# The mean's program of four engines is written out inside both branches instead of once behind them

## What was changed

The text of the mean is moved into a function `mean_part` on PE, ACT, DVE and POOL, word for word. It is called at the end of the `If` branch and again at the end of the `Else` branch. SP's program stays as it is: its part of the mean still stands once, behind both branches. The diff, cut:

```diff
         def _(pool):
+            def mean_part():
+                points_high(2)
+                pool.wait_ge(s_x1_all, 16 * HT)
+                for t in range(FIRST_BATCH):
...
                 pool.wait_ge(s_kq, 2 * KD * NG)
                 steps(pool, step)
+                mean_part()
             with pool.Else():
...
                 points_high(0)
                 points_high(1)
-            points_high(2)
-            pool.wait_ge(s_x1_all, 16 * HT)
...
+                mean_part()
         def _(pe):
+            def mean_part():
+                pe.wait_ge(s_x1, T)
+                first_chunk(1)
+                pe.wait_ge(s_mx, HT)
+                for n in range(2, FIRST):
+                    first_chunk(n)
+                def mean_tile(t, par):
+                    for q in range(NQ):
+                        mean_chunk(t, par, q, NQ * t + q)
+                mean_tiles(pe, mean_tile)
+
             with pe.If(flag > 0):
...
                 product(step_at(HT - 2), HT, 6)
                 product(step_at(HT - 1), HT, 7)
+                mean_part()
             with pe.Else():
...
                 first_chunk(0)
-            pe.wait_ge(s_x1, T)
-            first_chunk(1)
...
+                mean_part()
         def _(act):
+            def mean_part():
...
+                for n in range(1, 5):
+                    adj_high(n)
+                point_function(0, BATCH_COLS[2])
...
             with act.If(flag > 0):
...
                 product_out(step_at(HT - 2), 6)
                 product_out(step_at(HT - 1), 7)
+                mean_part()
             with act.Else():
...
                 adj_high(0)
...
+                mean_part()
         def _(dve):
+            def mean_part():
+                first_turn(1)
+                first_turn(2)
+                adj_low(1)
+                first_turn(3)
+                adj_low(2)
+                points_low(4)
...
             with dve.If(flag > 0):
...
                 tiles_out(step_at(HT - 1))
+                mean_part()
             with dve.Else():
...
                 adj_low(0)
-            first_turn(1)
-            first_turn(2)
...
+                mean_part()
```

More of the change, by code:

```diff
@@ L554, in points_high @@
                                            ALU.mult).then_inc(s_hi, 1)
+            def mean_part():
+                points_high(2)
+                pool.wait_ge(s_x1_all, 16 * HT)
+                for t in range(FIRST_BATCH):
+                    pool.wait_ge(d_scaled, t + 1)
+                    last = pool.tensor_tensor(res[:, t, 0:D], res[:, t, 0:D], x1_all[:, t, :], ALU.add)
+                    if t % BPC == BPC - 1:
+                        last.then_inc(s_out_first, 1)
             with pool.If(flag > 0):
@@ L955, in _, with function, mean_out, mean_squares @@
             flag = act.value_load(fast[0:1, 0:1], min_val=0, max_val=1)
+            def mean_part():
+                def function(fn, src, dst, squares, cols):
+                    asked()
+                    if src == "squares":
+                        act.activation(roots[:, :, cols], squares[:, :, cols], fn).then_inc(s_fa, 1)
+                    else:
+                        act.activation(v[dst][:, cols], v[src][:, cols], fn).then_inc(s_fa, 1)
+                def mean_out(t, par):
+                    act.wait_ge(d_mm, place_of(t, NQ - 1) + 1)
+                    bank_of_t = first_mean_bank[t] if isinstance(t, int) and t < 4 else mean_bank[par]
+                    act.copy(res[:, t, :], bank_of_t[:, 0:XW]).then_inc(d_nom, 1)
+                def mean_squares(t, odd, ready):
+                    kept = 6 * odd
+                    act.wait_ge(d_r, ready)
+                    act.activation(junk[:, 0], res[:, t, 0:D], ACT.Square, scale=rec[:, bass.ds(t, 1)],
+                                   accum_out=sq2[:, kept:kept + 1])
+                    act.activation(res[:, t, 0:D], res[:, t, 0:D], ACT.Relu, scale=turn[:, bass.ds(t, 1)])
+                    act.drain()
+                    act.activation(junk[:, 1], res[:, t, 0:D], ACT.Square, accum_out=sq2[:, kept + 1:kept + 2])
+                    act.drain()
+                    act.copy(mean_sq[:, 1:3, t], sq2[:, kept:kept + 2])
+                def mean_scaled(t):
+                    act.activation(res[:, t, 0:D], res[:, t, 0:D], ACT.Copy, scale=v[0][:, t:t + 1]).then_inc(d_scaled, 1)
+                for n in range(1, 5):
+                    adj_high(n)
+                point_function(0, BATCH_COLS[2])
+                adj_high(5)
+                point_function(1, BATCH_COLS[2])
+                adj_high(6)
+                adj_high(7)
+                point_function(2, BATCH_COLS[2])
+                for n in range(8, FIRST):
+                    adj_high(n)
+                def mean_tile(t, par):
+                    if is_step(t, T - 4):
+                        act.drain().then_inc(d_sq, 1)
+                    for q in range(NQ):
+                        n = NQ * (t - T + 4) + q if after(t, T - 5) and isinstance(t, int) else -1
+                        if n in FINISH_CHUNKS:
+                            function(*FINISH_FUNCTIONS[FINISH_CHUNKS.index(n)], mean_sq, slice(0, FIRST_BATCH))
+                        if n == 2 * NQ:
+                            act.wait_ge(d_v0, 1)
+                        if n >= 2 * NQ:
+                            n -= 2 * NQ
+                            for t0 in range(FIRST_BATCH * n // (2 * NQ), FIRST_BATCH * (n + 1) // (2 * NQ)):
+                                mean_scaled(t0)
+                        adj_high(NQ * t + q, q)
+                        if is_step(t, 3) and q > 0:
+                            mean_out(q - 1, (q - 1) % 2)
+                        if q in (1, 2) and par == 1 and after(t, 3):
+                            mean_squares(t - 4 + q, q - 1, t - 1)
+                    if is_step(t, 3):
+                        for first in range(2):
+                            mean_squares(first, first, 2)
+                    elif is_step(t, 4) or not isinstance(t, int) or t > 4:
+                        mean_out(t - 1, 1 - par)
+                mean_tiles(act, mean_tile)
+                mean_squares(T - 2, 0, T - 1)
+                mean_out(T - 1, 1)
+                mean_squares(T - 1, 1, T)
+                act.drain().then_inc(d_sq, 1)
+                for fn, src, dst in FINISH_FUNCTIONS:
+                    function(fn, src, dst, mean_sq, slice(FIRST_BATCH, T))
@@ L1046, in _ @@
                 adj_high(0)
[L1048 to L1109, removed]
@@ L1406, in _, with finish_root, finish_mean, finish_series @@
             flag = dve.value_load(fast[0:1, 0:1], min_val=0, max_val=1)
+            def mean_part():
[5 more added lines that the diff above has]
+                points_low(4)
+                first_turn(4)
+                adj_low(3)
+                first_turn(5)
+                adj_low(4)
+                points_root(2)
+                points_low(5)
+                first_turn(6)
+                adj_low(5)
+                points_norms(BATCH_COLS[2])
+                first_turn(7)
+                adj_low(6)
+                points_series(BATCH_COLS[2])
+                first_turn(8)
+                adj_low(7)
+                points_scaled(BATCH_COLS[2])
+                first_turn(9)
+                adj_low(8)
+                points_factor(BATCH_COLS[2])
+                points_edge(BATCH_COLS[2])
+                points_low(6)
+                points_low(7)
+                first_turn(10)
+                adj_low(9)
+                first_turn(11)
+                adj_low(10)
+                adj_turn(3, 1, 0, FIRST)
+                adj_low(11)
+                def finish_root(c):
+                    ts(mean_sq[:, 0, c], mean_sq[:, 1, c], -1.0, 1.0, ALU.mult, ALU.add)
+                    dve.drain()
+                    ts(mean_sq[:, 0, c], mean_sq[:, 0, c], EPS, None, ALU.max).then_inc(s_f, 1)
+                def finish_mean(c):
+                    function_done()
+                    ts(V[0][:, c], roots[:, 0, c], 1.0, None, ALU.add)
+                    dve.drain()
+                    dve.reciprocal(V[0][:, c], V[0][:, c])
+                    dve.drain()
+                    tt(V[1][:, c], V[0][:, c], roots[:, 1, c], ALU.mult)
+                    dve.drain()
+                    ts(V[2][:, c], V[1][:, c], EPS, CLIP, ALU.max, ALU.min)
+                    ts(V[1][:, c], V[1][:, c], EPS, None, ALU.max)
+                    dve.drain()
+                    artanh_start(V[2][:, c], V[5][:, c], V[6][:, c])
+                def finish_series(c):
+                    dve.drain()
+                    artanh_series(V[2][:, c], V[6][:, c], V[7][:, c])
+                    dve.reciprocal(V[1][:, c], V[1][:, c])
+                    dve.drain()
+                    tt(V[0][:, c], V[0][:, c], V[1][:, c], ALU.mult)
+                def finish_scaled(c):
+                    artanh_end(V[2][:, c], V[5][:, c], V[6][:, c], V[7][:, c])
```

(109 more changed lines are left out.)

67 lines of the change are left out of this document (removed).

## The program it belongs to

```python
h = relu(layernorm(x))
x = x + softmax((mask(q @ k.T * scale) + adj + adj) * where(mask, 1, -1e6)) * mask @ v   # layer 0
h = relu(layernorm(x))
XW  = mobius_matvec(W, h)                       # points: h @ W, rescaled row by row
g   = 2 / (1 - sum(XW * XW))                    # gamma
mean = (adj @ (g * XW)) / clamp(adj @ (g - 1))  # the weighted midpoint, 4096 x 4096 x 258
x = x + expmap0(relu(logmap0(scaled(mean))))    # layer 1, row by row
```

## Baseline

| what | us |
|---|---|
| median of 3 runs | 844.17 |
| the runs | 841.47, 846.86, 844.17 |
| the profiled execution | 846.85 |
| its span, first to last instruction | 845.0 |

### Its profile

One profiled execution on the slowest core, in us unless ns is written; L12 is line 12 of the kernel. 1 busy time (PEld: TensorE's weight loads), 2 busy tenths in 40 slices (PEclk: granted clock), 3 DMA queues, 4 the chain that ended last, 5 costly groups with the idle time before them and its releaser, 6 DMA issues.

```text
span 845.0 us, 14675 instructions
## 1 busy us (share of the span) xinstructions
PE 754.9 (89%) x4989; PEld 693.3 (82%) x4996; DVE 667.2 (79%) x1371; ACT 478.9 (57%) x866; POOL 66.0 (8%) x128
## 2 busy tenths in 40 slices
PE   4999889999999997988639699999999999999980
PEld 4888667788778886876538699999999999999980
DVE  6778567887887886878629978888988888888874
ACT  3444366677677676858334355555555555445853
POOL 0000010100010100130200200000000000000080
PEclk9999989999999998998959899999999999999995
DMA  5115276777667774754950859999999999998632
GB/s 137 51 53 223 109 293 220 265 289 285 234 238 252 266 281 161 254 195 102 226 125 1 177 115 208 197 198 202 193 196 193 191 193 190 194 211 177 146 127 75
DMA packets 53574, 157.24 MB, mean 186 GB/s; under 512 B 9232, under 2 KB 30992, under 8 KB 47376
## 3 DMA queue, kind: packets, MB, share of 16 engines
q1 hardware_dynamic: 53520, 156.60, 69.5%
HBM read 148.16 MB, written 8.42 MB: 185 GB/s over the span
## 4 chain that ended last, share of the span: by engine, by line
PE 59%; DVE 20%; DMA 6%; issue 6%; ACT 4%; DVEq 4%; SPq 1%; ACTq 0%
PE bank L630 49%; PE bank L762 5%; DVE least L1458 4%; DMA adjL<-in_adj 3%; DMA adjU<-in_adj 2%; DVE adjT_lo L1398 2%; DVE least L1442 2%; PE bank L696 2%; PE bank L748 1%; DVE X_lo L1378 1%; DVE bank L1390 1%; DVE v L1262 1%; DVE scores L1415 1%; ACT adjT_hi L951 1%; PE bank L622 1%
## 5 line engine op out<-in xcount | busy, mean ns | idle before, releaser
L630 PE MATMUL bank<-X_hi,adjT_hi 128*128 128x258 f32 x1024 | 292.0, 285 | 28.5 <-DVE adjT_lo L1398 28.3
L630 PE MATMUL bank<-X_lo,adjT_hi 128*128 128x258 f32 x1024 | 291.9, 285 | 0.0
L630 PE MATMUL bank<-X_hi,adjT_lo 128*128 128x258 f32 x1024 | 291.3, 284 | 0.0
L630 PEld LDWEIGHTS bank<-X_hi,adjT_hi 128*128 128x128 f32 x1024 | 195.5, 191 | 30.7 <-issue 23.6
L630 PEld LDWEIGHTS bank<-X_lo,adjT_hi 128*128 128x128 f32 x1024 | 196.0, 191 | 0.0
L630 PEld LDWEIGHTS bank<-X_hi,adjT_lo 128*128 128x128 f32 x1024 | 195.8, 191 | 0.0
L762 PE MATMUL bank<-values,probT 128*128 128x256 f32 x512 | 123.1, 385 | 4.4 <-ACT probT L991 4.4
L951 ACT CAST adjT_hi<-turned 128x1024 fp32r<-128x1024 f32 x64 | 67.1, 1048 | 75.9 <-PE bank L630 57.4
L762 PEld LDWEIGHTS bank<-values,probT 128*128 128x128 f32 x512 | 94.5, 193 | 18.2 <-ACT probT L991 5.5
L951 ACT CAST adjT_hi<-bank 128x1024 fp32r<-128x1024 f32 x64 | 64.8, 1013 | 69.3 <-PE bank L630 45.3
L1398 DVE TENSOR_TENSOR adjT_lo<-turned,adjT_hi 128x1024 fp32r<-128x1024 f32 x64 | 77.7, 1215 | 21.7 <-ACT adjT_hi L951 21.5
(11 more groups left out here) (172 smaller groups left out, 1117.6 us busy)
## 6 DMA issues: line engine op xcount, KB each, us to landing
adjL<-in_adj SPq DMA_DIRECT2D x120, 512.0 KB, 8.8
adjU<-in_adj SPq DMA_DIRECT2D x32, 1024.0 KB, 6.1
adjL<-in_adj SPq DMA_DIRECT2D x16, 2048.0 KB, 10.2
x_scratch<-x SPq DMA_DIRECT2D x16, 258.0 KB, 3.6
xin<-in_x SPq DMA_DIRECT2D x8, 512.0 KB, 3.8
xt<-in_x SPq DMA_DIRECT2D x16, 256.0 KB, 4.4
adj<-in_adj SPq DMA_DIRECT2D x8, 512.0 KB, 12.4
x_all<-x_scratch SPq DMA_DIRECT2D x16, 256.0 KB, 11.0
```

The costliest lines, as they stand in the source:

```text
L630: last = pe.matmul(dst, a[i][a_cols], b[j][b_cols], start=(k_first and n == 0), stop=(k_last and n == 2))
```

## Expected

PE was taken to bound the mean proper (476 to 765), DVE 440 to 476, with no engine working from 431 to 440. Median 844.17 - 8.1 for the gap, all else 0, gave 836.1 us, range 833.4 to 840.1.

## On the chip

New time over old: 0.9922, so faster.

| kernel | median us (runs) | ratio to the kernel before, 95% interval |
|---|---|---|
| before | 844.73 (6) | |
| changed | 837.79 (6, from 836.69 to 838.89) | 0.9922 (0.9896 to 0.9949) |

The median of the kernel before is now that of six runs. The change takes 6.9 us off, 0.8%; the forecast was 836.1 us. The profiled executions stand at 846.85 and 838.89 us, 7.96 us apart.

The account below looks back on a forecast made before the run.

Parts of the forecast that it names:

- The gap is ACT's jump and comes off whole: Before the mean, 431 to 440: ACT's 8.19 us of issue is its jump over Else; 8.1 us come off the span.
- The other jumps are worth nothing: Before the mean: the jumps of PE and DVE lie beside other work, POOL waits anyway; removing them gains nothing.
- What is late next is DVE's own work: After the gap, up to 476: DVE's work bounds the stretch and moves as one piece, no transfer holding it; 8.1 us kept.
- The price of the closing jumps: Before the closing drain: new jumps over Else on four engines, DVE's 5.4 us each, cost 0; 2.0 us at the upper end.
- The loops: Mean's 12 passes: moved loop code stays held, cost 0; rival of a fetch each pass, 65 us, some 901 us, chance 0.05.
- The clock at PE's second start: At 476 to 479.7 PE's half clock costs 1.85 us; another phase gives plus or minus 1.85, middle 0.
- The size for the median: Whole kernel: the gap is the same in each run, so 8.1 us come off the median 844.17, giving 836.1 us.
- second rival: End and clock: DVE's closing jump gives back 2.0 us, PE's clock 1.85 more; 838.1 to 840.0 us, chance 0.17.

Follow-up runs that it names:

- ACT alone: The kernel before with only ACT's mean written out inside the branch, PE, DVE and POOL still jumping over Else: 838.68 us, 0.9942 of the kernel before.
- all but ACT: The kernel before with the mean written out inside the branch on PE, DVE and POOL, ACT still jumping over Else: 845.78 us, 1.0002.
- short `Else`: The kernel before with ACT's Else cut down to one drain, so ACT still jumps, but to code close by: 840.35 us, 0.9942.

## Afterwards

### Why the prediction was right, step by step

**The gap is ACT's jump and comes off whole.** Right: 8.06 us at DVE's low part for 8.1 forecast, PE's wait at 4.0 for "about 4", PE's stretch from 468.34 for "near 468". (431.08 is where the chain turns to the jump; ACT's last copy ends at 431.22, with 8.04 us idle behind it. The sum isn't touched.) The trace could bear this reading, because it had what `adj_high(1)` waits for in place at 428.8. The runs with ACT alone, with all but ACT and with the short `Else` show it. The rule of the Trainium skill, Runtime: NRT & Kernel Launch, section Instruction fetch mechanics, that a branch to code not held stalls until it has been fetched, agrees with 0.2 us at the near jump and 2.4 to 8.0 us at the far one.

**The other jumps are worth nothing.** Right, by the same runs.

**What is late next is DVE's own work.** Right but for one step: from the low part of chunk 1 to PE's second start DVE is busy for 33.57 of 36.06 us, in the kernel before for 33.56 of 35.69. The stage moves as one piece up to 458.34, where the chain of the changed kernel has

```profile
458.34 0.41 issue
458.75 0.17 DVE v L1274
```

in place of a step of 0.04 us, so that PE's second start gains 7.7 us and not 8.06. Such a gap of 0.4 to 0.5 us stands there in all five profiles in which DVE's mean was moved and in none of the other five. So it comes with the move of DVE's code, which the prediction put at 0; what DVE does in it no row shows.

**The price of the closing jumps.** Too high: I took 5.4 us, and 8.2 at worst, from jumps beside a loading tile. They took 2.6 (ACT), 2.9 (DVE) and 3.4 us (PE). The result was the same, 0 for the engines. What I left out is the last store: its 0.6 us, which the run without closing jumps shows.

**The loops.** Right: from 513 to 766 the changed kernel's queues carry

```profile
q1 hardware_dynamic: 15910, 49.47, 92.6%
```

and no code at all.

**The clock at PE's second start.** The bound held: half clock for 4.96 us in place of 3.7, which costs 1.26 / 2 = 0.6 us more.

**The size for the median.** Mis-sized: I took the stall of one profile off the median, with the sentence that it is the same in each run. It was 8.04 and 7.05 us in two profiles of the kernel before, the second of an execution near the median, and 7.93 us with all but ACT. Of the 8.1 us, 6.9 showed in the medians. Up to 1 us of the difference can be the stall, 0.6 the last store, 0.6 the clock, 0.4 DVE's new gap; which part is which stays open, since the runs of the kernel before alone spread over 841.47 to 846.86. In the pair of profiles PE's second start came 476.03 - 468.34 = 7.7 us earlier, less 0.6 for the clock 7.1, but the last store was issued 841.7 - 833.1 = 8.6 us earlier: from PE's second start to that issue the changed kernel gained 1.5 us, for which I have no cause, and the store took 0.6 back.

That the profiled execution came out at 838.89 us, 0.14 from the 838.75 forecast, is therefore in part luck: the gain of 1.5 us without a known cause makes up for the losses of 0.4 (DVE's new gap), 0.6 (the clock) and 0.6 us (the last store), which the sum had at 0. The second rival was right in its places, the end and the clock, each with 0.6 us, though at the end it was the landing of the last store and not DVE's report. Its sum ends at 840.0; the range was put 0.1 further.

The changed kernel's runs lie closer together, 2.2 us against 5.4. A stall that stands in line for DMA would spread the times, but three readings don't settle that this is why.

### What to carry to other kernels

Where the trace has one engine idle for "issue" with everything it waits for in place, look for its last branch record: here a jump over a long unused branch cost a fetch of code, 2.4 us with the DMA engines empty, and 7 to 8 us with a tile of 2 MB on them. Put such a jump where the engine has nothing urgent behind it, or load the big tile after it. And when a stall goes, read the waits again at once: the next late thing was an order of instructions that was harmless as long as the stall hid it, and it was worth as much again.

### What was not expected of the hardware

The same jump on the same engine took 2.4 us with the DMA engines empty and 7.1 to 8.0 us behind 2 MB of data. And with code packets crossing at the end the last store took 3.6 to 3.9 us to land instead of 2.9 to 3.0, though the engines that jumped were not late themselves.
